# Block 1 of a four-layer kernel: the contraction gathered over eight tiles, and VectorE's work on a tile cut in other pieces

**Profile.** One profiled execution on the slowest core, in us unless ns is written; L12 is line 12 of the kernel. 1 busy time (PEld: TensorE's weight loads), 2 busy tenths in 40 slices (PEclk: granted clock), 3 DMA queues, 4 the chain that ended last, 5 costly groups with the idle time before them and its releaser, 6 DMA issues.

```text
span 519.2 us, 11541 instructions
## 1 busy us (share of the span) xinstructions
PE 443.9 (85%) x3371; PEld 398.4 (77%) x3371; DVE 435.6 (84%) x719; ACT 407.2 (78%) x546; POOL 281.7 (54%) x191
## 2 busy tenths in 40 slices
PE   1695899999999999999995288999992469999994
PEld 0692799999999999999995046999990116899993
DVE  4798588999889889999896975798999877589897
ACT  5586899999999999999995587877866178887871
POOL 6144566666666665666668300588880000187884
PEclk9997899999999999999998599999995769999997
DMA  5500000000000000000000000000000000000001
GB/s 139 123 3 1 1 2 1 0 0 0 0 0 0 0 0 0 0 0 0 0 0 1 0 0 1 2 0 0 0 1 0 0 2 1 1 1 0 1 0 41
DMA packets 3504, 4.17 MB, mean 8 GB/s; under 512 B 1769, under 2 KB 2732, under 8 KB 3482
## 3 DMA queue, kind: packets, MB, share of 16 engines
q1 hardware_dynamic: 2956, 3.41, 2.4%
q10 hardware_dynamic: 528, 0.52, 0.3%
HBM read 2.36 MB, written 0.52 MB: 6 GB/s over the span
## 4 chain that ended last, share of the span: by engine, by line
PE 77%; DVE 11%; ACT 5%; issue 4%; POOL 1%; DMA 1%; DVEq 0%; ACTq 0%; POOLq 0%
PE PB L1215 29%; PE PB L1321 23%; PE PB L1199 6%; PE PB L1303 5%; PE PB L1230 4%; PE PB L1287 3%; DVE XR L763 3%; PE PB L1222 3%; PE PB L1385 1%; ACT RELMSK L679 1%; PE PB L1168 1%; DVE BST L740 1%; DVE ROWD L968 1%; DMA X<-in_x 1%; DVE HAT L896 1%
## 5 line engine op out<-in xcount | busy, mean ns | idle before, releaser
L1215 PE MATMUL PB<-ARENA,HAT 128*128 x1152 | 181.6, 300 | 0.3 <-issue 0.3
L1215 PEld LDWEIGHTS PB<-ARENA,HAT 128*128 128x128 f32 x1152 | 161.6, 190 | 3.1 <-issue 0.9
L816 DVE TENSOR_TENSOR PROD<-PB,ROWH 128x480 f32<-128x480 f32 x192 | 117.8, 653 | 22.9 <-PE PB L1215 19.8
L1321 PEld LDWEIGHTS PB<-ARENA,HAT 128*128 128x128 f32 x1152 | 128.8, 192 | 3.3 <-issue 3.3
L1321 PE MATMUL PB<-ARENA,HAT 128*128 x1152 | 129.1, 275 | 2.4 <-ACT ARENA L669 2.4
L662 ACT ACTIVATE HAT<-ROWH,PCONST 32x1152 f32<-32x1152 f32 x72 | 90.2, 1253 | 11.0 <-PE PB L1321 10.1
L522 ACT ACTIVATE HAT<-PB 128x512 f32<-128x512 f32 x153 | 85.5, 598 | 12.2 <-PE PB L1199 11.7
L397 POOL TENSOR_TENSOR PROD<-PROD 128x720 f32<-128x720 f32 x32 | 53.8, 1682 | 59.3 <-DVE PROD L816 59.3
L530 ACT ACTIVATE HAT<-HAT,PCONST 128x1024 f32<-128x1024 f32 x66 | 82.9, 1257 | 0.5
L828 DVE TENSOR_REDUCE VAL<-PROD 128x144 f32<-128x1440 f32 x64 | 78.8, 1273 | 4.8 <-DVE PROD L816 1.5
L1199 PE MATMUL PB<-ARENA,SELB 110*128 (+1 forms) x306 | 60.2, 280 | 5.1 <-ACT HAT L522 2.9
(11 more groups left out here) (153 smaller groups left out, 598.6 us busy)
## 6 DMA issues: line engine op xcount, KB each, us to landing
X<-in_x SPq DMA_DIRECT2D x1, 512.0 KB, 3.9
ARENA<-PROD SPq DMA_DIRECT2D x4, 128.0 KB, 2.8
out<-RES SPq DMA_DIRECT2D x1, 512.0 KB, 2.6
ROWD<-in_selb SPq DMA_DIRECT2D x1, 495.0 KB
TOGEN<-in_togen SPq DMA_DIRECT2D x1, 288.0 KB
WR<-in_wr SPq DMA_DIRECT2D x2, 144.0 KB, 2.3
ARENA<-RES ACTq DMA_DIRECT2D x2, 128.0 KB, 3.2
ARENA<-RES SPq DMA_DIRECT2D x2, 128.0 KB, 3.6
```

The lines of the kernel that those rows point to most:

```text
L816: ins = nc.vector.tensor_tensor(prod.rearrange("p (m r w) -> p m r w", m=nb, w=w), z.rearrange("p (m r w) -> p m r w", m=nb, w=w), rowh.un ...
L1215: ins = nc.tensor.matmul(o, lhs, rhs, start=True, stop=True)
L1321: ins = nc.tensor.matmul(Z_BANK[j * 2 + k][:, (t - a) * R_COLS:(t - a + 1) * R_COLS].rearrange("p (y o) -> p y o", y=R_WIN), HATR[:, parit ...
```

**Timings so far.**

- time, median of 3 runs: 521.16 us (521.07 to 522.33)
- profiled execution: time, span: 521.03 us, 519.2 us
- PE busy: 443.9 us (85%)
- PEld (weight loads) busy: 398.4 us (77%)
- DVE (VectorE) busy: 435.6 us (84%)
- ACT (ScalarE) busy: 407.2 us (78%)
- POOL (GpSimd) busy: 281.7 us (54%)
- 150 to 200 us: PE, DVE, ACT, POOL busy: 50.00, 45.09, 46.07, 31.60 us
- granted TensorE clock, 150 to 200 us: 1.00

**Reference program.**

```python
x = x + L0(gn(x), feat_s, ...)        # block 1
x = x + L1(gn(x), ...)                # deformable, then L2 (3x3), L3 (deformable)
# in L0, for every pixel, group g and tap t:
py = offset_y + ky + row;  px = offset_x + kx + column
val = bilinear(feat_up[g], py, px) * mask[g, t]
out = einsum('bgtchw,goct->bgohw', val, w) + bias
return relu(out) + feat_arm
```

**Modification.** The loop goes by rounds of eight tiles, the same two tiles of each of the four images. `VALT` keeps the eight tiles; after the first tile of the next round twelve matmuls contract them, the four images in four column groups, and one VectorE addition takes the 128x256 result. VectorE multiplies two banks in one instruction. The sum of a tile's first four banks (GpSimd halves it first) comes after the first pair of the next tile; the last two banks are summed whole. VectorE makes chunks 2 and 3 of the hats, with the sign turned in the weights. The final transposition goes; most of the residual is added before the last tile's values.

```diff
-GROUPS = ((0, 1), (2, 3), (4, 5), (6, 7, 8))
...
+GROUPS = ((0, 1), (2, 3), (4, 5, 6), (7, 8))
+ACT_GROUPS = len(GROUPS) - 1
+DVE_GROUP = 1
...
+SPLIT = 4
+ROUNDS = STEPS // B
+RCOLS = STEP * PT
...
+EARLY = (ROUNDS - 1) * RCOLS
+HAT_ORDER = [0, None, 1, 2]
...
+        n_first = SPLIT * BANK_COLS
+        PRODA = [later(n_ft0, n_first), scratch[:, 0:n_first]]
+        PRODC = scratch[:, n_first:HALVES * K * BANK_COLS]
...
-        VALT = sb("VALT", [CHUNK, NCHUNK * PT])
...
+        VALT = sb("VALT", [CHUNK, B, NCHUNK, RCOLS])
...
+        YACC = sb("YACC", [P, (ROUNDS + 1) * RCOLS])
...
+        PBZ = ctx.enter_context(nc.psum_tensor("PBZ", [P, 4, 512], f32))
...
-                            half_sum(used0 + step * 12 + 4 + K)
+                            half_sum(used0 + step * 12 + 4 + SPLIT, 0)
...
-                            half_sum(used0 + step * 12 + 4 + (HALVES + 1) * K)
+                            half_sum(used0 + step * 12 + 4 + HALVES * K + SPLIT, 1)
...
-            def values(event):
+            def values(event, b, t):
...
                 act.wait_ge(S0["t_ready"], SEED + event + 1)
-                act.wait_ge(S0["w_ready"], SEED + event)
-                nc.scalar.copy(VALT[:, :], T_BANK[0:CHUNK, 0:NCHUNK * PT]).then_inc(S0["vt_done"], 1)
+                nc.scalar.copy(VALT[:, b, :, t * PT:(t + 1) * PT],
+                               T_BANK[0:CHUNK, 0:NCHUNK * PT].rearrange("p (q m) -> p q m", q=NCHUNK)
+                               ).then_inc(S0["vt_done"], 1)
...
+                            step = B * i + b
                             nfill = act.snap(fill0 + step + 1)
                             used = done0 + step * 12
                             absolute(1 - u, nfill, used, (0, 1))
                             row_absolute(nfill)
+                            act.wait_ge(S0["hat_done"], nfill * ACT_GROUPS + SEED)
                             column_hat(1 - u, nfill, GROUPS[0])
-                            values(event0 + step * STEP)
+                            values(event0 + step * STEP, (b - 1) % B, 1)
                             absolute(1 - u, nfill, used, (2, 3))
                             row_hat(nfill)
-                            absolute(1 - u, nfill, used, (4,))
-                            column_hat(1 - u, nfill, GROUPS[1])
-                            absolute(1 - u, nfill, used, (5, 6))
+                            absolute(1 - u, nfill, used, (4, 5, 6))
                             column_hat(1 - u, nfill, GROUPS[2])
-                            values(event0 + step * STEP + 1)
+                            if b == 0:
+                                act.wait_ge(S0["w_ready"], round0 + i + (SEED + 1))
+                            values(event0 + step * STEP + 1, b, 0)
                             absolute(1 - u, nfill, used, (7, 8))
                             column_hat(1 - u, nfill, GROUPS[3])
-                    values(event0 + TILES)
+
+                    act.wait_ge(S0["y_done"], round0 + (SEED + ROUNDS))
+                    nc.scalar.activation(RES[:, 0:EARLY], YACC[:, RCOLS:RCOLS + EARLY], ACT.Relu,
+                                         bias=BIAS[:, 0:1]).then_inc(S0["half_made"], 1)
+                    values(event0 + TILES, B - 1, 1)
 
 
...
-            act.wait_ge(ld_w0, 128)
-            for j in range(2):
-                act.wait_ge(s["res_mm"], j + 1)
-                nc.scalar.activation(RES[:, j * 512:(j + 1) * 512], D_BANK[j][:, :], ACT.Relu,
-                                     bias=BIAS[:, 0:1]).then_inc(s["x_done"], 1)
+            act.wait_ge(s["y_zero"], 2)
+            nc.scalar.activation(RES[:, EARLY:HW], YACC[:, RCOLS + EARLY:], ACT.Relu, bias=BIAS[:, 0:1]).then_inc(s["x_done"], 1)
 
...
-                shifted_copies(n, X)
+                shifted_copies(n, X if n == 3 else RES)
+                if n == 1:
...
+                for flipped in (WT0[64:CHUNK, 0, :], WT0[0:32, 1, :]):
+                    link(nc.vector.tensor_scalar(flipped, flipped, -1.0, None, ALU.mult))
...
-                def tile_step(parity, t, n0, event, tiles):
...
-                            PROD[:, half, 0:K * BANK_COLS].rearrange("p (m w) -> p m w", w=w)[:, :, 0:rows],
-                            AX.X, ALU.add).then_inc(s["val_ready"], 1)
+                def dve_hats(parity, fill):
+
+                    group = GROUPS[DVE_GROUP]
+                    hat = hat_fill(parity)[:, CHUNKS[group[0]][0]:sum(CHUNKS[group[-1]])]
+                    dve.wait_ge(s["abs_done"], fill * len(CHUNKS) + (group[-1] + 1 + SEED))
+                    nc.vector.tensor_scalar(hat, hat, 1.0, 1.0, ALU.min, ALU.subtract).then_inc(s["hat_last"], 1)
+
+                def sum_first(t, count):
+
+                    dve.wait_ge(s["half_sum"], count)
+                    nc.vector.tensor_reduce(VAL[:, t, 0:SPLIT * K * 16],
+                                            PRODA[t].rearrange("p (m w) -> p m w", w=w)[:, :, 0:w // 2],
+                                            AX.X, ALU.add).then_inc(s["val_ready"], 1)
+
+                def tile_step(parity, t, n0, event, vals, tiles, fill, result):
+
+                    rowh = ROWH[:, parity, 0:STEP * NREL * w].rearrange("p (t n) -> p t n", t=STEP)[:, t, :]
+                    for k in range(0, HALVES * K, 2):
+                        dve.wait_ge(s["val_ready"], vals + (SEED - 1 if k == 0 else SEED))
+                        dve.wait_ge(s["z_ready"], SEED + n0 + k + 2)
+                        bank = (t * 6 + k) % 4
+                        prod = PRODA[t][:, k * BANK_COLS:(k + 2) * BANK_COLS] if k < SPLIT else PRODC
+                        nc.vector.tensor_tensor(
+                            prod.rearrange("p (k m r w) -> p k m r w", k=2, m=nb, w=w),
+                            PBZ[:, bank:bank + 2, 0:BANK_COLS].rearrange("p k (m r w) -> p k m r w", m=nb, w=w),
+                            rowh[:, k * nb * w:(k + 2) * nb * w].rearrange("p (k m w) -> p k m w", k=2, m=nb
+                                                                           ).unsqueeze(3).to_broadcast([P, 2, nb, CG, w]),
+                            ALU.mult).then_inc(s["z_free"], 2)
+                        if k == 0:
+                            sum_first(1 - t, tiles)
+                        if k == 2 and t == 1:
+                            dve_hats(1 - parity, fill + 1)
+                            if result is not None:
+                                add_result(*result)
+                    dve.wait_ge(s["z_free"], n0 + HALVES * K + 4)
+                    dve.wait_ge(s["t_ready"], SEED + event)
+                    nc.vector.tensor_reduce(VAL[:, t, SPLIT * K * 16:], PRODC.rearrange("p (m w) -> p m w", w=w),
+                                            AX.X, ALU.add).then_inc(s["val_ready"], 1)
...
 
-                def add_result(event, e, tpar):
-                    dve.wait_ge(s["w_ready"], SEED + event + 1)
-                    y = YACC[:, bass.ds(e * C, C)]
...
-                                            ALU.add).then_inc(s["y_done"], 1)
+                def add_result(turn, i):
+                    dve.wait_ge(s["w_ready"], turn + (SEED + 1))
+                    y = YACC[:, bass.ds(i * RCOLS, RCOLS)]
...
+                    vals0 = dve.snap(v * (TILES * HALVES + 1))
+                    first_hats(fill0, v * (ACT_GROUPS - 1))
+                    round0 = dve.snap(v * (ROUNDS + 1))
+                    with dve.Fori(0, ROUNDS) as i:
+                        for b in range(B):
+                            step = dve.snap(i * B + b)
+                            for t in range(STEP):
+                                tile = step * STEP + t
+                                dve.wait_ge(s["row_ready"], SEED + (fill0 + step) * STEP + t + 1)
+                                tile_step(b % 2, t, n00 + tile * 6, event0 + tile, vals0 + tile * HALVES, tile0 + tile,
+                                          fill0 + step, (round0 + i, i) if b == 0 else None)
+
+                    sum_first(1, tile0 + TILES)
+                    dve.wait_ge(s["half_made"], v + 1)
+                    nc.vector.tensor_tensor(RES[:, 0:EARLY], RES[:, 0:EARLY], X[:, 0:EARLY], ALU.add).then_inc(s["half_added"], 1)
+                    dve.wait_ge(s["half_added"], v + 1)
+                    statistics(0, RES)
+                    dve.wait_ge(s["val_ready"], vals0 + (TILES * HALVES + 1 + SEED))
                     nc.vector.memset(SUMR[1], 0.0).then_inc(sum_zero, 1)
-                    add_result(event0 + TILES, B, 0)
+                    add_result(round0 + ROUNDS, ROUNDS)
...
+            nc.vector.tensor_tensor(RES[:, EARLY:HW], X[:, EARLY:HW], RES[:, EARLY:HW], ALU.add).then_inc(s["x_added"], 1)
+            dve.wait_ge(s["x_added"], 1)
+            link(statistics(1, RES))
 
...
-                def contract(event, wpar):
+                def contract(event, turn):
                     pe.wait_ge(s["vt_done"], SEED + event + 1)
```

(130 more changed lines are left out.)

41 lines of the change are left out of this document (19 added, 22 removed).

**After the run.** Change in run time: +11.7%.

The changed kernel took 584.11 us, median of 4 runs (579.3 to 589.82), against 521.16 us before: 1.117 times the time, 95% interval 1.1085 to 1.1258. It is slower, as forecast, and by 63 us where 45 were forecast; the range ended at 580.

A forecast was written before the change was run, and what follows sets the result against it. It took block 1's loop as bound by a ring through TensorE and VectorE, with TensorE full as well. Terms: 521 + 43 (ring) + 6 (contraction) - 2 (tail) = 568 us; it predicted 566, range 550 to 580.

The forecast's parts named there:

- a ring through TensorE and VectorE: Block 1's loop: transposition, banks 3 to 5, multiplication, reductions, next transposition; 6.96 us growing to 8.3 per tile, 43 us over 32 tiles.
- the blocked contraction: Block 1's loop: it delays the next tile's first pair by some 1.5 us, four times, 6 us in all.
- The price of the pairs and the late sum: VectorE in block 1's loop: about 1.09 us per two-bank multiplication, near 1.1 us per sum of 960 elements.
- VectorE's hats: VectorE in block 1's loop: 0.69 us, largely falling into its wait for banks 4 and 5.
- TensorE's clock: TensorE in block 1's loop: the prediction's sum had no term for it.
- ahead of the loop: The stretch before block 1's loop: the prediction's sum had no term for it.
- a gain behind the loop: The tail: perhaps 2 us gained, as the result's transpositions go and most of the residual is added early.
- the saved matmuls: TensorE in block 1's loop: six contraction matmuls fewer per tile; alone, about 3 us saved per eight tiles.
- The forecast's other side: Block 1's loop: TensorE runs far enough ahead to hide the late sum, giving 508 us; chance of faster 0.06.

**Why the direction was right and the size was not.**

**The main cause is as forecast: a ring through TensorE and VectorE that the change made longer.** TensorE transposes a tile's sums between banks 2 and 3 of the next tile. The change lets these sums wait until VectorE has multiplied the next tile's first pair of banks, and banks 3 to 5 wait in turn behind the transposition. The forecast put the ring at 8.3 us per tile (before: 6.96). The trace shows 8.2 to 8.3 at full clock, with TensorE idle 1.34 to 2.07 us a tile ahead of the transposition. With the transposition moved behind bank 5, and VectorE's work unchanged, the kernel took 545.93 us in place of 581.89 (the median of the changed kernel without its longest run); with the late sum put back into its own tile, 547.96. Over the loop, at full clock, the ring and the blocked contraction cost 46 us of the 63, where 49 were forecast.

One reading of the kernel before was too strong: the forecast called its loop bound by this ring. Inside that loop TensorE never waited for the sums (only once, 2.84 us, behind the last tile); its own work set the pace, and the sums were done 0.25 us ahead of the transposition (162.17 and 162.42 us). So the ring was there with almost no slack, which is why nearly all that the change put into it came out as time.

**The price of the pairs and the late sum was right.** The forecast added the instructions of the longer ring one by one. From start to start 1.07 us were measured for each instruction of 960 elements, 1.09 to 1.1 forecast. VectorE's hats, 0.69 us, do lie in one of its waits, as said.

**The blocked contraction was right.** 1.5 us of delay per eight tiles were forecast. Its matmuls take 1.50 us; the tile with it takes 9.49 us and the next 8.38, together 1.35 more than two others.

**Failed step: the sum held no term for TensorE's clock.** The forecast put the clock at nothing, though it made TensorE idle in every tile. In the profiled execution the granted clock fell to 0.79 over some tiles, between 2.4 and 1.2 GHz, and those took 9.9 us, with the contraction 11.2. Before the change TensorE was busy nearly throughout the loop and the clock was 1.00. With four unused matmuls in each wait, which shorten it by about 1.1 us (1.93 to 0.84), the loop ran at 1.00 and the kernel took 573.64 us, 8 less than 581.89. In the profiled execution, the longest, the clock cost 12.6 us of the loop, 2.6 of them in the first tile, which ran at a low clock (0.50 from 65 to 70 us); in a run with GpSimd's memsets moved it cost 6.6. The four runs spread from 579.3 to 589.8 us as their mean granted clocks go from 0.936 to 0.923, while the filled kernel's runs lie within 0.8 us. The Trainium skill, "TensorE: Matmul & The Clock Gate", section "A second HAM failure mode: psum-queue depth-cycling", tells of a kernel in which brief idling between groups of matmuls lets the clock swing between its two levels; by that, the trace agrees: waits of 1.34 to 2.07 us per tile, and stretches at 0.79 to 0.91.

**Failed step: nothing was counted ahead of the loop.** The loop's first transposition started 7.8 us later than before. GpSimd's memset of the enlarged `VALT`, 2.71 us, stood beside VectorE's casts, which then took 5.86 us in place of 3.28 and held back TensorE's first transpositions. With the two memsets moved to a place where GpSimd waits, the first transposition came at 58.56 us in place of 65.34. About 3.3 us of that are the memsets': with them in their old place and only the waits of the loop filled, it came at 61.83. The rest goes with VectorE's last two hats ahead of the loop, 5.25 us in the changed kernel and 2.78 in those two. VectorE's turn of the weights' sign, 1.55 us, is new there as well; no run prices it. The Trainium skill, "SBUF — State Buffer", section "Who interferes with whom", says that in VectorE's two-port modes, which a cast can enter, whichever of VectorE and GpSimd issues first keeps the shared pair of ports for its whole instruction and the other is blocked. The times agree: the first cast ended within 0.1 us of GpSimd's last memset in both kernels, at 14.85 and at 17.50 us; the mode of a cast is in no trace.

**Failed step: a gain behind the loop.** 2 us were taken off for the result's transpositions and the early residual. From the last transposition of sums to the end it is 241.5 us, 239.6 before. The traces show where. Up to the next layer's normalisation the gain is there, but it is 0.6 us (7.37 in place of 7.93), as the last blocked contraction took 2.78 us, at a granted clock of 0.50. Then the normalisation's first VectorE instruction took 4.44 us in place of 3.17; in both kernels it ended 0.3 us behind the last of GpSimd's memsets beside it. The next 24 matmuls took 5.31 us in place of 4.59, at a granted clock of 0.53 in place of 0.61. That the memsets hold the normalisation is not tested by a run.

Together: 568 forecast by the sum (566 was put forward), 7.8 ahead of the loop, 3.9 behind it (2.0 not gained, 1.9 lost) and 12.6 of clock, less 2.6 that ring and contraction cost less than counted, are 589.7 us; the profiled execution took 589.82. The other three runs have no trace; they are 3.5 to 10.5 us shorter, at higher mean clocks.

**What the saved matmuls were worth.** The forecast's other side, 508 us, asked that the late sum be hidden. With the transposition behind bank 5 it is hidden, and a tile costs TensorE 6.11 us in place of 6.8 to 7.0. But a second ring then held every other tile at 8.5 us: GpSimd's half sum starts a bank later and takes 2.56 us in place of 1.68, so the row distances came late, ScalarE waited for them in order, and TensorE for ScalarE. With ScalarE's row pass moved back as well the kernel took 519.83 us, 0.9968 times the time before: with both rings open the change's parts are worth 1.3 us, and the same instructions in the changed kernel's order take 62 us more (581.89).

**What to carry to other kernels.**

When each engine waits for another's last piece, add up one turn of the ring, instruction by instruction, and price a change by what it puts into the ring; busy shares and the count of saved instructions don't show it. A piece of work that is put off "until there is time" is on the path if an in-order engine has later work queued behind its consumer: move the consumer back as well, and look for the next ring. Where a change makes TensorE idle in every turn, leave room for its clock, and follow a buffer that grows to the memset that clears it.

**What was not expected of the hardware.**

- Idle stretches of 1.34 to 2.07 us in a turn of 8.2 us let TensorE's granted clock fall now and then, at different tiles in each trace; with about 1.1 us more of matmuls per turn it stayed at 1.00, and unused work made the kernel 8 us faster. Each tile with a fall took 1.7 us longer (9.9 in place of 8.24).
- A cast of 128x128 elements on VectorE took 5.86 us in the changed kernel, 3.28 in the kernel before and 2.04 with the memsets moved away, by how long GpSimd's memsets beside it lasted.
- The blocked contraction, 24 records of 256 columns on four column groups, took 1.50 us at full clock and 2.78 us at the loop's end, at a granted clock of 0.50, behind a transposition for which TensorE had waited 3.75 us.
